# Second attention of a four-layer kernel: weight sums computed in the feed-forward, and the turn of the halves split in two

## The diff under test

The sum of the four projection matrices of each group is made once, by GpSimd during the feed-forward, and stored to an internal tensor in HBM; each attention step loads it as a fifth matrix beside the four. At the turn, the three additions that read `a_ps_y` are made by VectorE in the second step of the second half, ScalarE copies the next residual into `a_ps_y` in that step, and the norm follows after the third step. Two steps are taken out of the loop of the second half on each engine for this.

```diff
+        self.sums = nc.dram_tensor("a1_weight_sums", (G1, P, D), F32, kind="Internal").ap()
...
 # feed_forward0, SyncE, at its end
-            sp.dma_start(gw.p_raw[:], wproj[0]).then_inc(gw.p_in, 16)
+            sp.wait_ge(sum_out, 16 * G1)
+            sp.dma_start(gw.p_raw[:, 0:QG, :], wproj[0]).then_inc(gw.p_in, 16)
+            sp.dma_start(gw.p_raw[:, QG, :], gw.sums[0]).then_inc(gw.p_in, 16)
...
 # feed_forward0, GpSimd
+            def weight_sums():
+                for g in range(G1):
+                    raw, out = gw.p_raw, wsum[:, g % 2, :]
+                    if g >= 1:
+                        pool.wait_ge(sum_sb, 3 * g)
+                    pool.dma_start(raw[:, 0:QG, :], wproj[g]).then_inc(sum_in, 16)
+                    pool.wait_ge(sum_in, 16 * g + 16)
+                    if g >= 2:
+                        pool.wait_ge(sum_out, 16 * (g - 1))
+                    nc.gpsimd.tensor_tensor(out, raw[:, 0, :], raw[:, 1, :], ALU.add).then_inc(sum_sb, 1)
+                    for j in range(2, QG):
+                        pool.wait_ge(sum_sb, 3 * g + j - 1)
+                        nc.gpsimd.tensor_tensor(out, out, raw[:, j, :], ALU.add).then_inc(sum_sb, 1)
+                    pool.wait_ge(sum_sb, 3 * g + 3)
+                    pool.dma_start(gw.sums[g], out).then_inc(sum_out, 16)
...
+            weight_sums()
             for half in range(2):
                 for i in range(T // 2):
                     power(2 * half + i + 2, pair_tmp["ve"], pair_tmp["rstd"], 2)
...
 # attention1, GpSimd
                 if half == 1:
+                    work(first + 1, 1)
+                    work(first + 2, 0)
                     norm(0)
-                with pool.Fori(0, G1 // 2 - 1) as it:
+                with pool.Fori(half, G1 // 2 - 1) as it:
...
 # attention1, ScalarE
-                if j == QG:
-                    act.wait_ge(wsum_sb, 3 * n + 3)
...
+            def residual(half):
+                act.wait_ge(res_sb, T)
+                for s in range(S):
+                    last = nc.scalar.activation(ps_y[:, s, :], tile(half, s), ACT.Copy)
+                last.then_inc(y_start, 1)
...
                 for s in range(1, S):
                     if before:
                         o_high(n - 1, s)
+                    if turn and s == 1:
+                        residual(1)
...
                 if half == 1:
                     first_sum(0)
+                    work(first + 1, 1, half, turn=True)
+                    work(first + 2, 0, half)
...
 # attention1, VectorE
-            def weight_sum(n):
-                ...
-            def residual(half):
-                for s in range(S):
-                    last = nc.vector.tensor_copy(ps_y[:, s, :], tile(half, s))
-                last.then_inc(y_start, 1)
...
                 if before:
                     o_low(n - 1, 1)
+                if turn:
+                    dve.wait_ge(y0_sb, 1)
+                    for s in range(1, S):
+                        add_first(0, s)
                 for i in range(T):
                     products(n, e, i)
                     if before and i < 2:
                         o_low(n - 1, i + 2)
                     sums(n, i)
-                    if i == 0:
-                        weight_sum(n)
...
+            def add_first(half, s):
+                dve.wait_ge(y_ps, S * G1 * (half + 1) - S + s + 1)
+                nc.vector.tensor_tensor(tile(half, s), ps_y[:, s, :], tile(half, 0), ALU.add).then_inc(res_sb, 1)
...
                 if half == 1:
+                    work(first + 1, 1, half, turn=True)
+                    work(first + 2, 0, half)
                     norm(0)
-                    residual(1)
-                with dve.Fori(0, G1 // 2 - 1) as it:
+                with dve.Fori(half, G1 // 2 - 1) as it:
```

More of the change, by code:

```diff
@@ L131, in __init__ @@
         self.nc = nc
-        self.q_raw, self.p_raw = sb("q_raw", [P, KC, QKV]), sb("p_raw", [P, QG, D])
+        self.q_raw, self.p_raw = sb("q_raw", [P, KC, QKV]), sb("p_raw", [P, QG + 1, D])
+        self.sums = nc.dram_tensor("a1_weight_sums", (G1, P, D), F32, kind="Internal").ap()
         self.wq2 = [[sb(f"wq{e}{i}", [P, KC, QKV], F32R) for i in "hl"] for e in range(2)]
@@ L817, in feed_forward0 @@
         d2 = [[sb(f"d{e}{i}", [P, D], F32R) for i in "hl"] for e in range(2)]
+        wsum = sb("wsum", [P, 2, D])
         th, gated, h = sb("th", [P, T * P]), sb("gated", [P, T * P]), sb("h", [P, T * P])
@@ L831, in feed_forward0 @@
         w_ps, w_sb = sem("w_ps"), sem("w_sb")
+        sum_in, sum_sb, sum_out = sem("sum_in"), sem("sum_sb"), sem("sum_out")
         dve_own = sem("dve_own")
@@ L1087, in attention1 @@
         q_raw, p_raw, wq2 = gw.q_raw, gw.p_raw, gw.wq2
-        wsum = sb("wsum", [P, D])
         wp2 = [[sb(f"wp{e}{i}", [P, PROJ, D], F32R) for i in "hl"] for e in range(2)]
@@ L1107, in attention1 @@
         zt_ps, zt_hi, zt_lo, dt_ps, dt_hi, dt_lo = (sem(n) for n in ("zt_ps", "zt_hi", "zt_lo", "dt_ps", "dt_hi", "dt_lo"))
-        d_sb, wsum_sb = sem("d_sb"), sem("wsum_sb")
+        d_sb = sem("d_sb")
         v0_hi, v0_lo, v0_kept = sem("v0_hi"), sem("v0_lo"), sem("v0_kept")
@@ L1137, in _ @@
                     sp.wait_ge(wp_lo, PROJ * n)
-                    sp.dma_start(p_raw[:], wproj[g]).then_inc(p_in, 16)
+                    sp.dma_start(p_raw[:, 0:QG, :], wproj[g]).then_inc(p_in, 16)
+                    sp.dma_start(p_raw[:, QG, :], gw.sums[g]).then_inc(p_in, 16)
         @block.gpsimd
@@ L1148, in p_low @@
                 pool.wait_ge(wp_hi, PROJ * n + j + 1)
-                raw = p_raw[:, j, :] if j < QG else wsum[:]
-                nc.gpsimd.tensor_tensor(wp2[e][1][:, j, :], raw, wp2[e][0][:, j, :].bitcast(F32),
+                nc.gpsimd.tensor_tensor(wp2[e][1][:, j, :], p_raw[:, j, :], wp2[e][0][:, j, :].bitcast(F32),
                                         ALU.subtract).then_inc(wp_lo, 1)
@@ L1183, in p_high @@
                 if j == 0:
-                    act.wait_ge(p_in, 16 * n + 16)
-                if j == QG:
-                    act.wait_ge(wsum_sb, 3 * n + 3)
-                raw = p_raw[:, j, :] if j < QG else wsum[:]
-                nc.scalar.activation(wp2[e][0][:, j, :], raw, ACT.Copy).then_inc(wp_hi, 1)
+                    act.wait_ge(p_in, 32 * n + 32)
+                nc.scalar.activation(wp2[e][0][:, j, :], p_raw[:, j, :], ACT.Copy).then_inc(wp_hi, 1)
             def o_high(n, s):
@@ L1218, in values0, with work @@
                                          ACT.Copy).then_inc(v0_hi, 1)
-            def work(n, e, half, before=True, after=True, next_x=False):
+            def residual(half):
[3 more added lines that the diff above has]
+                last.then_inc(y_start, 1)
+            def work(n, e, half, before=True, after=True, next_x=False, turn=False):
                 act.wait_ge(kv_ps, 2 * n + 1)
@@ L1255, in _ @@
                     first_sum(0)
-                with act.Fori(0, G1 // 2 - 1) as it:
+                    work(first + 1, 1, half, turn=True)
+                    work(first + 2, 0, half)
+                with act.Fori(half, G1 // 2 - 1) as it:
                     for e in range(2):
@@ L1335, in weighted, with work @@
                 return nc.vector.tensor_tensor(out, v, spread(pr[:, s0 - 1:T, t, :], 3, DH1), ALU.mult)
-            def work(n, e, half, before=True, next_x=False):
+            def work(n, e, half, before=True, next_x=False, turn=False):
                 values0(n, e, half, n - G1 * half)
@@ L1373, in norm @@
                 for i, (new, pair) in enumerate((((1, 2), (1, 2)), ((3,), (0, 3)))):
-                    for s in new:
-                        dve.wait_ge(y_ps, S * G1 * (half + 1) - S + s + 1)
-                        nc.vector.tensor_tensor(tile(half, s), ps_y[:, s, :], tile(half, 0), ALU.add).then_inc(res_sb, 1)
+                    if half == 1:
+                        for s in new:
+                            add_first(1, s)
                     dve.wait_ge(res_sb, T * half + new[-1])
@@ L1389, in _ @@
                 if half == 1:
+                    work(first + 1, 1, half, turn=True)
+                    work(first + 2, 0, half)
                     norm(0)
-                    residual(1)
-                with dve.Fori(0, G1 // 2 - 1) as it:
-                    own.enter(it, 6)
+                with dve.Fori(half, G1 // 2 - 1) as it:
+                    own.enter(it - half, 6)
                     for e in range(2):
                         work(first + 2 * it + 1 + e, 1 - e, half)
-                    own.leave(G1 // 2 - 1)
+                    own.leave(G1 // 2 - 1 - half)
                 work(first + G1 - 1, 1, half, next_x=half == 0)
@@ L1519, in _ @@
                 work(first, 0, half, 0, before=half == 1)
-                with pe.Fori(0, G1 // 2 - 1) as it:
+                if half == 1:
+                    work(first + 1, 1, half, half)
+                    work(first + 2, 0, half, half)
```

(1 more changed line is left out.)

## The program it belongs to

```python
x = hidden_states                                    # (4, 256, 512), float32
x = _layernorm(x + _L0_attn_ref(x, Wq, Wkv, Wo))
x = _layernorm(x + _L0_ffn_ref(x, ln_w, gate_w, up_w, down_w))
x = _layernorm(x + _L1_attn_ref(x, weight_qkv, weight_proj))
x = _layernorm(x + _L1_ffn_ref(x, ...))

def _L1_attn_ref(tokens, weight_qkv, weight_proj):   # attends over the FIRST axis (4 long), causal
    # S, B, H = 4, 256, 512; 8 groups of 4 query heads, head size 128
    qkv = jnp.einsum('sbh,ph->sbp', tokens, weight_qkv)
    ...
    attn = jax.nn.softmax(scores, axis=-1)           # (B, 32, 4, 4)
    out = jnp.einsum('bhst,bhtd->bhsd', attn, v)
    return jnp.einsum('sbe,he->sbh', out, weight_proj)
```

## Baseline

| what | value |
|---|---|
| time, median of 3 runs | 979.13 us (979.02 to 981.63) |
| profiled execution, own time | 982.71 us |
| its span | 981.0 us |
| PE busy | 869.5 us (89%) |
| DVE busy | 718.3 us (73%) |
| ACT busy | 427.7 us (44%) |
| POOL busy | 378.6 us (39%) |
| load of `a_p_raw` (1 MB), issue to landing, median | 4.8 us |
| four copies of the next residual into `a_ps_y` (L1328) | 2.47 us |

### One profiled run, no edit

How to read it: one execution, slowest core, us unless ns; L and a number is a source line. 1 busy time by engine, 2 the same in 40 slices (tenths; PEclk the granted TensorE clock), 3 DMA queues, 4 the chain that set the end, 5 groups by cost and what they waited for, 6 DMA issues and landing times. The chain is left out here.

```text
span 981.0 us, 14021 instructions
## 1 busy us (share of the span) xinstructions
PE 869.5 (89%) x4848; PEld 716.1 (73%) x4848; DVE 718.3 (73%) x1008; ACT 427.7 (44%) x1078; POOL 378.6 (39%) x264
## 2 busy tenths in 40 slices
PE   4688989886999998999978999999695989999977
PEld 4576767654788886888757888888584878787755
DVE  6878888885654457444448888888878978888856
ACT  3689898883333342333333333333341333333220
POOL 1345354453200000000316556566743556555243
PEclk9799999997999999999979999999798999999989
DMA  7000000000132333333112222222022122222002
GB/s 271 23 23 1 23 0 0 1 1 1 63 119 94 99 91 102 113 112 96 53 65 91 107 84 107 106 108 106 41 108 108 42 106 105 109 106 110 2 11 86
DMA packets 19863, 73.49 MB, mean 75 GB/s; under 512 B 3824, under 2 KB 3824, under 8 KB 15856
## 3 DMA queue, kind: packets, MB, share of 16 engines
q1 hardware_dynamic: 19824, 72.99, 20.6%
HBM read 70.88 MB, written 2.10 MB: 74 GB/s over the span
## 5 line engine op out<-in xcount | busy, mean ns | idle before, releaser
L376 POOL TENSOR_TENSOR a_p<-a_p,a_rinv 128x1024 f32<-128x1024 f32 x64 | 94.7, 1501 | 124.3 <-DVE a_rinv L545 124.3
L145 POOL TENSOR_TENSOR a_wq0l<-a_q_raw,a_wq0h 128x768 fp32r<-128x768 f32 x32 | 62.6, 1974 | 167.3 <-ACT a_wq0h L140 167.3
L416 ACT ACTIVATE a_p<-a_sc,a_nmax 128x256 f32<-128x256 f32 (+1 forms) x256 | 112.9, 449 | 16.7 <-DVE a_nmax L539 15.6
L145 POOL TENSOR_TENSOR a_wq1l<-a_q_raw,a_wq1h 128x768 fp32r<-128x768 f32 x32 | 63.4, 2006 | 90.0 <-ACT a_wq1h L140 90.0
L973 DVE SCALAR_TENSOR_TENSOR f_gated<-f_th,f_ps_g 128x512 f32<-128x512 f32 x28 | 19.2, 687 | 98.2 <-ACT f_th L899 98.2
L1278 DVE TENSOR_TENSOR early<-a_ps_p,early 128x1536 f32<-128x1536 f32 (+2 forms) x48 | 58.5, 1220 | 18.9 <-PE a_ps_p L222 17.2
L899 ACT ACTIVATE f_th<-f_ps_g 128x512 f32<-128x512 f32 x28 | 16.7, 597 | 120.3 <-PE f_ps_u L222 120.3
L1324 DVE TENSOR_TENSOR a_wsum<-a_wsum,a_p_raw 128x512 f32<-128x512 f32 x32 | 62.3, 1948 | 1.1
L702 PE MATMUL a_ps_t<-ident,a_p 128*128 128x128 f32 x384 | 56.5, 285 | 3.4 <-ACT a_pt_k L441 3.4
L1285 DVE TENSOR_REDUCE a_sc<-early 128x12 f32<-128x1536 f32 (+2 forms) x48 | 58.1, 1211 | 0.6
L702 PEld LDWEIGHTS a_ps_t<-ident,a_p 128*128 128x128 f32 x384 | 44.6, 145 | 15.4 <-issue 9.9
(11 more groups left out here) (327 smaller groups left out, 2890.0 us busy)
## 6 DMA issues: line engine op xcount, KB each, us to landing
a_q_raw<-wqkv SPq DMA_DIRECT2D x15, 1536.0 KB, 7.7
a_p_raw<-wproj SPq DMA_DIRECT2D x16, 1024.0 KB, 4.8
gu_raw<-ffn SPq DMA_DIRECT2D x28, 512.0 KB, 4.1
early<-ffn SPq DMA_DIRECT2D x28, 256.0 KB, 2.6
a_xs<-hidden SPq DMA_DIRECT2D x4, 512.0 KB, 3.9
x<-hidden SPq DMA_DIRECT2D x1, 2048.0 KB, 13.3
out<-l_y SPq DMA_DIRECT2D x8, 256.0 KB, 2.2
a_q_raw<-wqkv SPq DMA_DIRECT2D x4, 384.0 KB, 3.4
```

What stands on the lines that cost most here:

```text
L145: self.nc.gpsimd.tensor_tensor(self.wq2[e][1][:, kc, :], self.q_raw[:, kc, :], self.wq2[e][0][:, kc, :].bitcast(F32), ALU.subtract).then_i ...
L376: nc.gpsimd.tensor_tensor(p[:, c % 2, :, :], p[:, c % 2, :, :], spread(rinv[:, c % 2, t, :], 2, p.shape[-1]), ALU.mult).then_inc(done, 1)
L416: last = nc.scalar.activation(p[:, c % 2, j, :], s[:, c % 2, j, :], ACT.Exp, bias=nmax[:, c % 2, j:j + 1], accum_out=rsum[:, c % 2, t, j:j ...
```

## Expected

It took TensorE's waits for VectorE in the second attention, about 34.5 us, as the time to win. Gains of 4, 4, 8, 8 and 2 us, less 2 us cost, took 979.1 to 955; it said 956 us, range 948 to 967.

## Measured

Run time went up by 2.4%.

The changed kernel takes 1003.45 us (median; 1002.66 to 1004.22) against 979.08 us for the kernel before on the same chip: a ratio of 1.0243, 95% interval 1.0224 to 1.0263. It is slower by 24 us, where 956 us was forecast.

A forecast was written before the change was run, and what follows sets the result against it.

The forecast's parts named there:

- 5 us a step lighter: Second attention, 16 steps: three VectorE adds leave each step, two of them at 1.95 us each, some 5 us a step.
- all that TensorE waits for there is VectorE: Second attention: TensorE waits only for VectorE, about 34.5 us together; its own work stays, so only waits can be won.
- 11.6 us of these waits: Second attention, waits for `a_otl` outside the turn of the halves: fall from 11.6 to about 3 us (-8).
- The turn: Turn of the halves, second attention: TensorE's 12.08 us wait shrinks to 4 us of stall (-8).
- The first step and the half turn: Second attention: the first step's 4.5 us wait nearly goes (-4); the sum ahead of two half-turn products gives another -4.
- The clock term: Short stretches at the lower clock behind TensorE's stalls in the second attention: about 2 us more gained.
- The feed-forward: GpSimd makes the sums there: eight groups of about 12 us, 98 us in all, ending near 370 us; 2 us cost allowed.
- The rival that the forecast named for a slower kernel: Feed-forward: GpSimd groups take 17 us or more, norm 38 us late, time about 990 us; slower given 0.05.

## Looking back

### Why the prediction was wrong

The prediction said: TensorE's waits in the second attention are VectorE's doing; VectorE gets 5 us a step lighter; so the waits shrink by 26 us, and 979 us becomes 956. Measured were 1003.45 us against 979.08 us, a ratio of 1.0243 (1.0224 to 1.0263).

**The main cause.** Every step of this attention closes a loop: GpSimd's last low part of the projection weights releases SyncE's load of projection weights, the load of the next query weights stands behind it in SyncE's order, ScalarE splits what lands, and GpSimd starts again. Before the change this loop takes 24.49 us in the first half, level with TensorE's own 24.31 us, and about 24.4 us in the second, where TensorE alone would need 22.87 us. The change lengthens it to 27.05 us, so the steps grow. With only the order of the loads changed, the changed kernel took 966.31 us against 981.57 us (0.9837), and the kernel before, given the same order, 968.67 us against 981.30 us (0.9874). The order is worth 13 us without the change and 37 us with it, and with the loop cut in both kernels nothing of the loss is left: the longer loop is its cause. Between the starts of its first and its last step the attention took 392.0 us before and 415.7 us after, 4.8 us more in the first two steps, 10.1 us in the next five, 2.7 us in the two around the half turn and 6.0 us in the last six, which hold the turn.

**The step that failed: "all that TensorE waits for there is VectorE".** The row of waits named VectorE's `a_otl` (the low part of the outputs) as the releaser, and that was taken as the resource that runs out. The forecast had 11.6 us of these waits, those outside the turn, fall to about 3 us; all waits for `a_otl` together went from 23.7 to 37.9 us. VectorE is only the last link. VectorE waited for ScalarE's high part, ScalarE for the load of the query weights, and that load for GpSimd. Two rows of the trace before show it: ScalarE idle for 2.48 us on that load in a steady step, and GpSimd idle for 9.57 us until ScalarE's high part. In the changed kernel the chain is whole: ScalarE waits 5.02 us for the load, VectorE 2.98 us for ScalarE, TensorE 2.57 us for VectorE. In a steady step VectorE's sums stood off the path: with the query load put ahead, the kernel before, sums and all, runs steps of 24.31 us, TensorE's pace.

**The term that was not in the sum: what VectorE's instructions meet when they move.** VectorE was to get 5 us a step lighter. The instructions taken out had 80 us in all, but its busy time fell by 32 us. Two of the adds take 4.49 us beside GpSimd's low parts of the query weights and 1.42 us with GpSimd idle, so more than half of what was to be saved in such a step was a collision, and the collision moved. Taken out of the step, the sums let the weighted products come earlier, beside GpSimd's five low parts. Those rose from 6.77 to 8.83 us, and the weighted products themselves from 3.58 to 6.78 us. The kernel before with nothing but these sums left out took 994.06 us against 981.57 us (1.0125), with steps of 25.8 us. The other way round, the changed kernel with three useless adds put back in their place took 991.43 us against 981.57 us (1.0093), with steps of 25.5 us and the low parts at 6.77 us. By these the collision makes 1.3 to 1.5 us of the 2.56 us a step.

**The extra load was not priced at all.** The sum's own load of 256 KB goes out between the projection load and the query load: 0.51 us later issue and 0.65 us longer to the first high part, on the loop, the other 1.0 to 1.2 us of the 2.56.

**The turn: partly right.** The forecast had the wait of 12.08 us at the turn of the halves shrink to 4 us, by lighter steps and by additions moved ahead. That wait is gone, and the longest wait for `a_otl` is 5.6 us. With the old turn and the sums moved, the kernel took 1009.14 us against 981.57 us (1.0281), so the new turn does not cost and seems to gain a few us, which the intervals do not separate.

**The first step and the half turn: the waits went, the time did not.** The forecast took 4 us off each. The wait of 4.5 us in the first step did go, and its time went to the step behind it: the two together take 45.8 us before and 50.7 us after. At the half turn (last step of the first half to first of the second) the wait for VectorE fell from 6.3 to 1.7 us, and a wait of 7.3 us for GpSimd took its place (0.4 us before), since GpSimd reaches the differences of the next half only behind its slower low parts: with the three adds put back and the low parts quick again, no such wait is over 2.1 us.

**The clock term: not seen.** Another 2 us were to come from shorter stretches at the lower clock behind the stalls. The mean granted clock of the span is 0.958 of full speed in both kernels; from 540 to 700 us it went from 1.00 to 0.96, and from 760 to 940 us from 0.97 to 0.93.

**The feed-forward: mechanism right, size too small.** The forecast had 12 us a group, an end near 370 us and 2 us of cost. The load of a group was priced at 4.8 us and took 7.6 us as GpSimd issued it. A group took 12.9 us, GpSimd was ready at 372.54 us, and TensorE's wait at that turn rose by 5.0 us (3.3 to 8.3). This is read from the traces; a kernel that isolates it was not run. The rival that the forecast named for a slower kernel, GpSimd being 38 us late here, did not happen. The kernel was slower for another reason.

### What to carry to other kernels

When a row says that TensorE waits for VectorE, follow the wait back until an engine or a load is reached that waits for nothing, or until the chain comes back to where it began. A closed loop through a load whose issue waits behind another load can set the step, as here, whatever the named engine has to do. If the pace of such a loop is level with the bottleneck's, cut the loop first (order the loads by when their buffers come free), then take work away. And work that is taken off one engine moves all that follows it in the step: look at what the moved instructions will run beside.

### What the runs showed of the hardware

- VectorE and GpSimd slow each other when GpSimd reads SBUF and VectorE has both inputs there: a VectorE `TENSOR_TENSOR` of 128x1536 with both inputs in SBUF took 1.76 us without and 2.77 us with GpSimd's low parts beside it, the next two 1.82 and 4.01 us together, and a GpSimd low part of 128x512 about 1.35 and 1.77 us. VectorE's sum over one SBUF input of 128x1024 stayed at 1.21 us beside the low parts. The Trainium skill ("SBUF — State Buffer", section "Summary: rules for kernel authors") has one of the two block fully for the length of the other's instruction; here both engines lost time, which fits with each waiting by turns, and no run separates that from sharing.
- Less work can cost time and useless work can save it: three VectorE adds a step taken out gave +1.25%, and the same adds put into the changed kernel moved it from 1.0243 to 1.0093 of the kernel before.
- A 1 MB load issued by GpSimd took 7.6 us from issue to landing, in the feed-forward, where SyncE's load of the same tensor took 4.8 us (medians). Other loads ran beside both, in the feed-forward its own weights, in the attention the query weights issued 0.86 us later, and no run isolates the cause.
